# Gate products 1 and 2 of the last batch issued earlier, in other PSUM banks, with tile 1's mixes moved up

## The diff under test

Only the last batch and the tail are touched. TensorE issues gate product 1 right behind gate product 0, ahead of the turn of tile 3; gate 2 stands between the two halves of the key products, and gate 3 behind the second half. The gates' banks become rotating0, attn_bank, rotating1, rotating0. On ScalarE the high parts of tile 1's mixes come ahead of the copy of turn 2, and the tanh of gates 0 and 1 on either side of the copy of turn 3; on GpSimd the low parts of tile 1 come ahead of tile 2's edge and tile 3's reciprocal root.

```diff
--- before.py
+++ after.py
@@ -163,7 +163,7 @@
         bank_of.update({use: spare[name] for use, name in SPARE_BANKS.items()})
 
         first_query_bank = {("query", m): bank for m, bank in enumerate((probs_bank, attn_bank, rotating[0], rotating[1]))}
-        tail_bank = {("gate", t): rotating[t % 2] for t in range(QT)}
+        tail_bank = {("gate", t): bank for t, bank in enumerate((rotating[0], attn_bank, rotating[1], rotating[0]))}
         tail_bank.update({(what, n): score_banks[n] for what in ("key", "value") for n in range(4)})
 
 
@@ -733,6 +733,7 @@
 
                     pe.wait_ge(read["value"], b * QT)
                     gate(b, 0, range(MATMULS), tail_bank).then_inc(done["gate"], 1)
+                    gate(b, 1, range(MATMULS), tail_bank).then_inc(done["gate"], 1)
                 use("query", 0)
                 use("query", 1)
                 use("turn2", 3)
@@ -760,9 +761,6 @@
                 made[what](f, n, range(MATMULS), tail_bank).then_inc(done[what], 1)
 
 
-            pe.wait_ge(read["proj"], NB * QT)
-            tail("gate", 1)
-
             pe.wait_ge(scores_biased, NB * QT * G)
             for half in range(2):
 
@@ -773,10 +771,12 @@
                                  lambda s, c: mixed_key[:, s, c, tokens])
                     if half == 1:
                         mm.then_inc(done["key"], 1)
-            for t in range(2, QT):
-
-                pe.wait_ge(read["gate"], f * QT + t - 1)
-                tail("gate", t)
+
+                if half == 0:
+                    pe.wait_ge(read["proj"], NB * QT)
+                else:
+                    pe.wait_ge(read["gate"], f * QT + 1)
+                tail("gate", 2 + half)
             for t in range(QT):
 
                 pe.wait_ge(act_low, f * CT + t + 1)
@@ -996,13 +996,23 @@
                 after((split_x_high, 3))
                 mix_key_high(b, 0)
                 mix_gate_high(b, 0)
+                if last:
+                    mix_key_high(b, 1)
+                    mix_gate_high(b, 1)
                 turn2_out(b, 2)
-                mix_key_high(b, 1)
-                mix_gate_high(b, 1)
+                if not last:
+                    mix_key_high(b, 1)
+                    mix_gate_high(b, 1)
                 mix_key_high(b, 2)
+                if last:
+                    mix_gate_high(b, 2)
+                    gate_out(b, 0, tail_bank)
                 turn2_out(b, 3)
+                if last:
+                    gate_out(b, 1, tail_bank)
                 mix_key_high(b, 3)
-                mix_gate_high(b, 2)
+                if not last:
+                    mix_gate_high(b, 2)
                 mix_gate_high(b, 3)
 
 
@@ -1018,9 +1028,6 @@
             with act.Fori(1, NB - 1) as b:
                 batch(b, True, False)
             batch(NB - 1, True, True)
-            gate_out(NB - 1, 0, tail_bank)
-            gate_out(NB - 1, 1, tail_bank)
-
             def tail_relu(m):
                 act.wait_ge(done["key"], (NB - 1) * CT + m + 1)
                 if m < 2:
@@ -1491,9 +1498,12 @@
                 rstd2_of(b, 2)
                 after((rstd1_of, None), (split_x_low, 3))
                 mix_low(b, 0)
+                if last:
+                    mix_low(b, 1)
                 edge(b, 2)
                 rstd2_of(b, 3)
-                mix_low(b, 1)
+                if not last:
+                    mix_low(b, 1)
                 difference(b, 2)
                 edge(b, 3)
                 difference(b, 3)
```

## The computation

```python
def ffn(x, W_r, W_k, W_v, mu_r, mu_k):            # x: layer norm of the residual stream
    x_prev = jnp.concatenate([jnp.zeros((B, 1, C), x.dtype), x[:, :-1, :]], axis=1)
    xr = mu_r * x + (1.0 - mu_r) * x_prev           # mixed_gate
    xk = mu_k * x + (1.0 - mu_k) * x_prev           # mixed_key
    r = jax.nn.sigmoid(jnp.einsum('btc,dc->btd', xr, W_r))      # gate products
    k = jnp.einsum('btc,dc->btd', xk, W_k)                      # key products
    k_act = jnp.square(jax.nn.relu(k))
    return r * jnp.einsum('btc,dc->btd', k_act, W_v)            # value products

x = x + jnp.tanh(g_xattn[0]) * attention(layernorm(x), ctx_1024, ...)
x = x + jnp.tanh(g_ffn[0]) * ffn(layernorm(x), ...)
```

## The kernel as it stood

| what | before |
|---|---|
| time, median of 3 runs | 1329.17 us (1328.59 to 1329.61) |
| the profiled execution's own time | 1330.07 us |
| its span in the profile | 1328.3 us |
| TensorE (PE) busy | 1287.4 us, 97% |
| VectorE (DVE) busy | 1067.3 us, 80% |
| ScalarE (ACT) busy | 838.1 us, 63% |
| GpSimd (POOL) busy | 786.9 us, 59% |
| mean granted TensorE clock | 0.995 |

### Profiler output for the unedited kernel

The page is one execution under the profiler, slowest core; times in us unless marked ns, Lnnn a source line. Parts: engine busy times, 40 slices in busy tenths (PEclk is TensorE's granted clock), DMA queues, the critical chain, the costliest instruction groups (busy, mean ns, idle before and its releaser), DMA issues.

```text
span 1328.3 us, 30833 instructions
## 1 busy us (share of the span) xinstructions
PE 1287.4 (97%) x9848; PEld 1047.3 (79%) x9848; DVE 1067.3 (80%) x2830; ACT 838.1 (63%) x2866; POOL 786.9 (59%) x731
## 2 busy tenths in 40 slices
PE   6999799999999999999999999999999999999998
PEld 6888587878777887777778777778788787878877
DVE  5648688888888888888878888888888888888864
ACT  4327476584839576584948667584948667584932
POOL 0003666666676766666676766667676666667651
PEclk9999899999999999999999999999999999999999
DMA  7763302222030402213040312213040312212000
GB/s 247 249 177 106 95 2 81 79 72 87 32 127 0 126 32 72 86 59 99 17 141 0 105 54 72 86 46 113 8 150 0 88 70 72 86 41 78 10 25 32
DMA packets 75280, 103.72 MB, mean 78 GB/s; under 512 B 26864, under 2 KB 33008, under 8 KB 75248
## 3 DMA queue, kind: packets, MB, share of 16 engines
q1 hardware_dynamic: 75248, 103.31, 25.0%
HBM read 78.62 MB, written 24.67 MB: 78 GB/s over the span
## 4 chain that ended last, share of the span: by engine, by line
PE 79%; DVE 9%; issue 5%; DMA 4%; POOL 1%; ACT 0%; DVEq 0%; POOLq 0%; SPq 0%; ACTq 0%
PE rotating L479 56%; PE score_bank L545 5%; PE attn_bank L649 4%; PE score_bank L479 4%; PE probs_bank L638 4%; PE attn_bank L638 3%; DMA rstd_row<-rstd_scratch 3%; PE score_bank L561 1%; DVE gated L1181 1%; DVE probs L1106 1%; DVE norm L1154 1%; DMA rstd_scratch<-rstd 1%; DVE stats L1142 1%; DVE attn_t L1125 1%; DVE mix_k L1164 1%
## 5 line engine op out<-in xcount | busy, mean ns | idle before, releaser
L856 ACT ACTIVATE probs<-probs,neg_max 128x120 f32<-128x120 f32 x1024 | 390.9, 389 | 6.3 <-DVE neg_max L1110 6.2
L1410 POOL TENSOR_TENSOR probs<-probs,recip 128x960 f32<-128x960 f32 x128 | 232.0, 1813 | 177.7 <-DVE recip L1121 177.7
L1106 DVE SCALAR_TENSOR_TENSOR probs<-mask_in,score_bank 128x120 f32<-128x120 f32 x1024 | 213.8, 271 | 25.2 <-PE score_bank L545 23.8
L479 PE MATMUL rotating<-w_proj,attn_t 128*128 128x512 f32 x768 | 196.7, 406 | 9.9 <-DVE attn_t L1125 9.9
L856 ACT ACTIVATION_READ_ACCUMULATOR probs<-probs,neg_max 128x1 f32 x1024 | 198.4, 194 | 0.0
L479 PE MATMUL rotating<-w_gate,mixed_gate 128*128 128x512 f32 x768 | 194.0, 398 | 0.5 <-POOL mixed_gate L1440 0.5
L479 PE MATMUL rotating<-w_value,xt_or_act 128*128 128x512 f32 x720 | 180.9, 400 | 0.0
L479 PEld LDWEIGHTS rotating<-w_proj,attn_t 128*128 128x128 f32 x768 | 143.5, 192 | 46.8 <-issue 15.7
L479 PE MATMUL rotating<-mixed_key,w_key 128*128 128x512 f32 x720 | 178.8, 397 | 0.0
L479 PE MATMUL rotating<-xt_or_act,w_query 128*128 128x512 f32 x744 | 177.3, 394 | 0.0
L1110 DVE TENSOR_REDUCE neg_max<-probs 128x4 f32<-128x480 f32 x256 | 167.2, 653 | 8.8
(11 more groups left out here) (121 smaller groups left out, 2204.1 us busy)
## 6 DMA issues: line engine op xcount, KB each, us to landing
x_again<-in_x_dram SPq DMA_DIRECT2D x64, 256.0 KB, 2.8
xt_raw<-in_x_t_dram SPq DMA_DIRECT2D x16, 1024.0 KB, 7.8
xs<-in_x_dram SPq DMA_DIRECT2D x64, 256.0 KB, 5.0
out_dram<-gated SPq DMA_DIRECT2D x64, 256.0 KB, 2.0
rstd_row<-rstd_scratch SPq DMA_DIRECT2D x16, 256.0 KB, 5.3
value_scratch<-gated SPq DMA_DIRECT2D x16, 240.0 KB, 2.8
mask_in<-in_mask_dram SPq DMA_DIRECT2D x16, 240.0 KB, 2.8
keys_t<-key_scratch SPq DMA_DIRECT2D x16, 240.0 KB, 4.7
```

The lines of the kernel that those rows point to most:

```text
L479: mm = pe.matmul(bank, stationary(a, c), moving(b, c), start=(i == 0), stop=(i == MATMULS - 1))
L856: e = act.activation(probs[:, t % 2, head, :], probs[:, t % 2, head, :], ACT.Exp, bias=neg_max[:, t % 2, head:head + 1], accum_out=sums[:, ...
L1106: z = dve.scalar_tensor_tensor(out=probs[:, t % 2, head, :], in0=neg_dist[:, t, :], scalar=SLOPES[head], in1=score_banks[j][:, g * NK:(g + ...
L1410: pool.tensor_tensor(part, part, recip[:, t % 2, heads].unsqueeze(2).to_broadcast((P, H // 2, NK)), ALU.mult)\
```

## Timing with the edit

The edit hardly moved the run time (-0.19%).

| | before | after |
|---|---|---|
| time, median of 14 runs each | 1330.95 us (1328.59 to 1332.78) | 1328.85 us (1325.80 to 1330.55) |
| the profiled execution's own time | 1330.07 us | 1327.02 us |
| its span | 1328.3 us | 1325.2 us |
| TensorE busy | 1287.4 us | 1285.7 us |
| mean granted TensorE clock | 0.995 | 0.997 |

The ratio after to before is 0.9981, 95% interval 0.9973 to 0.9990: about 2.5 us faster, between 1.3 and 3.6 us. The three runs of before that were known ahead of the change had a median of 1329.17 us; over all 14 it is 1330.95 us. 1328.85 us lies above the upper end of the forecast range, 1327.7 us.

The account below looks back on a forecast made before the run. TensorE's unbroken chain from the second half of the key products to the value products was taken to set the end. Waits of 4.4 us plus 1.6 us of clock, less about 2 us, gave about 4 us: 1325.2 us, between 1323.3 and 1327.7.

Parts of the forecast that it names:

- the clock's 1.6 us: Second half of the key products: filling the gap ahead of it returns up to 1.6 us, 7.50 us against the first's 5.91.
- part of the slow clock would stay: Last batch on TensorE: the net of about 4 us comes with part of the slow clock still there.
- The sum over TensorE's waits: Last batch on TensorE: gates 1 and 2 fill waits of 2.06, 0.49 and 1.88 us, 4.4 us in all.
- 2 us given back: Last batch: later start of turn 2 and gate 0, plus gate 2's wait, together cost about 2 us.
- the last tile's chain end about when it did: Last tile's turn, difference, mixes and low parts: with gate 1 ahead of its turn, they end about when they do now.
- the start of turn 2 and gate 0: Tile 1's low parts on GpSimd overlap VectorE's work there, putting 0.7 to 1.2 us on this start.
- the wait in front of gate 2: Between the halves of the key products: gate 2 waits some 1 us for tile 2's low part.
- the three operations that were to be slowed: VectorE's second mix of tile 1, normalisation of tile 2 and finish before gate 0, overlapped by tile 1's low parts on GpSimd.
- the time would end slower: Overlap delays the last tile's mixes about 3 us more than gate 2 hides, clock low again: about 1330.5 us; chance 0.04.
- faster by over 0.2%: Whole kernel's time: faster by over 0.2%, chance 0.77; within 0.2% had 0.19.

## Looking back

### Why the forecast had the direction and not the size

In this part the closing stretch is the time from the start of the last attention projection on TensorE to the start of the value products; the second half is that of the key products.

**The main cause of the measured outcome.** The change makes the kernel about 2.5 us faster (ratio 0.9981, 0.9973 to 0.9990), because one gate product of 2.75 us no longer stands between the second half of the key products and the value products. In the kernel before the start of that half is set by the last tile's chain (turn, copy, edge, difference, mixes, low part) and not by TensorE's load: it comes 19.9 to 20.0 us into the closing stretch in all four traces of that kernel, though the first half ended 1.4 to 1.6 us later in three of them. In both traces of the change it comes at 20.4 us, right behind gate 2; the last tile's chain ends 0.2 to 0.3 us before that. Behind it stand 11.3 us before (second half, gates 2 and 3: 1313.12 - 1301.81) and 8.5 us after (second half, gate 3: 1311.77 - 1303.26). So 2.8 us are saved behind that point and 0.4 us are lost in front of it: 2.4 us, the value products at 31.3 us against 28.9 us. From there to the end both kernels take 15.1 to 15.2 us. For the 0.4 us the trace shows this: the copy of the last turn stands behind one more cast and a tanh on ScalarE, and behind it on GpSimd's list stands tile 2's gate part, which gate 2 waits for. In the last tile's own chain VectorE's mix for the keys also takes 3.16 us and not 2.15 beside two subtractions of GpSimd. The timeline of all engines, of the kernel before, with the copy of the last turn and the low part of the last tile:

```profile
1292.35 0.58 ACT L880 COPY xn2t<-probs_bank 128x512 f32<-128x512 f32 x1
...
1299.05 1.26 POOL L1437 TENSOR_TENSOR mixed_key<-square,mixed_key 128x512 fp32r<-128x512 f32 x1
```

and of the change, with the tanh ahead of that copy:

```profile
1293.59 0.59 ACT L909 ACTIVATE gated<-rotating 128x512 f32<-128x512 f32 x1
1294.07 0.58 ACT L880 COPY xn2t<-probs_bank 128x512 f32<-128x512 f32 x1
...
1300.02 1.33 POOL L1444 TENSOR_TENSOR mixed_key<-square,mixed_key 128x512 fp32r<-128x512 f32 x1 [1.41 <-ACT mixed_key L885]
```

The copy of the last turn starts 11.9 us after the start of the last projection before (1292.35 - 1280.43) and 12.9 us after (1294.07 - 1281.20). The low part of the last tile ends at 19.9 us before (1299.05 + 1.26) and 20.2 us after (1300.02 + 1.33). Most of the delay is won back in this chain, as GpSimd makes tile 2's gate part while VectorE is still at that mix, and not behind it. That gate part ends at 1297.31 + 1.31 = 1298.62, gate 2 starts at 1298.76 after a wait of 1.44 us and runs up to the second half at 1301.60. So about half of the 0.4 us is the chain's and the rest gate 2's end behind it.

**The step that failed: the clock's 1.6 us.** The forecast read 7.50 us for the second half of the key products in one trace, with a granted clock of 0.59 in its first 3.8 us, against 5.91 us for the first half, and added up to 1.6 us for a filled gap. This is a term of the sum that was mis-sized: up to 1.6 us was forecast, and against the usual trace it is worth nothing. The forecast said that part of the slow clock would stay, but its 4 us are 6.0 less 2, with the whole 1.6 us in them. In that trace it was there and went away: the closing stretch fell by 3.8 us, close to the forecast of 4. But three further traces of the same kernel have the slow stretch on gate 1, behind the 2.05 us wait for the last normalised tile (4.57, 4.42 and 4.37 us instead of 2.97). There TensorE ends its first half 1.4 to 1.6 us later, waits 0.3 to 0.6 us instead of 1.88, and starts the second half at the same point of the stretch. In these three of four executions the slow clock costs the kernel before nothing, so taking it away gives nothing. 3.8 less 1.4 (32.7 - 31.3) is the 2.4 us. The forecast took one execution's clock for a property of the kernel.

**The sum over TensorE's waits.** It counted 4.4 us of waits to be filled and 2 us given back. By the first pair of traces it is 4.43 us and 1.99 us, nearly exact. The sum holds as bookkeeping, but the same 2.4 us come out for another reason than that each filled wait is a gain. The forecast rightly had the last tile's chain end about when it did (19.9 us before, 20.2 after), and didn't say that this end fixes the start of the second half; that its sum of waits came out is in part luck. With gate 1 put in front of the last turn, and gate 2 left behind the keys, the 2.06 and 0.49 us vanish and 3.08 us stand in front of the second half; the time did not change (ratio 1.0003, 0.9994 to 1.0012). That wait belongs to the chain of the last tile, and work is worth moving only to where it leaves the path behind that chain. The one trace of this kernel had a closing stretch of 30.5 us, 0.8 us under the usual one of before: the last tile's chain ended 0.7 us earlier, and no product ran slow. It was the fastest of the 11 executions, 2.6 us under their median, and four of the others had a mean granted clock of 0.994 against its 0.997. So a slow stretch behind the 3.08 us wait may take the 0.8 us back in others of them; that is not shown, and the interval of the times (0.8 us faster to 1.6 us slower) leaves it open.

**Why gate 1 had to move too.** With gate 2 alone between the halves the kernel was 1.5 us faster by the ratio (0.9989, 0.9980 to 0.9997), less than the whole change by 1.0 us in the middle of two intervals that overlap. Its trace shows where the rest is: gate 1 took 4.52 us at a clock of 0.61 behind the wait of 2.06 us, and as gate 2 now filled the gap that used to hide this, the second half started at 22.2 us instead of 20.4. Gate 1 in front of the turn leaves waits of 0.55 and 1.44 us, and in both traces of the change no product of this stretch ran slow. That it never does is not shown: the two had mean granted clocks of 0.997 and 0.996, and four of the 14 timed executions 0.995, as all four traces of before. The change with tile 1's mixes put back had a wait of 3.08 us ahead of gate 1, gate 1 at 4.39 us, and a closing stretch of 31.1 us; its time was between the same and 2.3 us faster (0.9992, 0.9983 to 1.0000). The moved mixes are what keeps that wait away. Without the slow clock behind the wait its stretch would have been 29.4 us, by an estimate from its rows (1.7 us shorter), so it is the clock that makes the wait dear.

**What was given back.** The forecast had 0.7 to 1.2 us for the start of turn 2 and gate 0, and about 1 us for the wait in front of gate 2. From the last projection's start gate 0 begins at 3.15 us before and 4.01 us after, 0.9 us later, and gate 2 waits 1.44 us. The reason held in the main: of the three operations that were to be slowed, tile 1's second mix takes 3.66 us and not 2.62, where two subtractions begin beside it and not one, and the finish, the last step of a tile's output, 1.48 us and not 0.75; the normalisation of tile 2 takes 0.53 us, as before, but starts later. The Trainium skill, page GPSIMD Engine Reference, section 1. Specifications, says that GpSimd shares its SBUF interfaces with VectorE, with contention for instructions with two SBUF inputs. The mixes have two, and the 3.66 us against 2.62 agree.

**The time itself.** 1325.2 us was forecast from a median of 1329.17 us over three runs; the median of 14 is 1330.95 us. The last projection began between 1280.4 and 1283.8 us in ten traces whose products up to there are the same, so one run or three say little about a microsecond. The result, 1328.85 us, lies above the range of 1323.3 to 1327.7 us. Of the 3.65 us between forecast and result, 1.8 us are this base, and the rest, 1.9 us, is the gain of 4.0 us that was forecast against 2.1 us by the medians, most of it the clock's term. The direction was right, and that the time would end slower was rightly held unlikely; faster by over 0.2% had 0.77, and the ratio came out at 0.19%, with an interval that lies on both sides of that mark.

**The clock's place.** In ten traces of six kernels the slow stretch of these last products was in two places or absent. It was behind the first wait, on gate 1, in six of them: three of the kernel before, gate 2 moved alone, the mixes put back, and the kernel before with eight unread matmuls added between the halves (1331.97 us, ratio 1.0002, 0.9994 to 1.0011). That last one was to show what filling the gap alone does to the clock, and as gate 1 was slow ahead of it (4.57 us), it doesn't. The stretch was behind the second wait in one trace of before, and absent in three: both of the change, and the one with a wait of 3.08 us in front of the second half. The Trainium skill, page TensorE: Matmul & The Clock Gate, Part 1, says that the window over which TensorE's activity is watched is free-running and doesn't reset when the kernel starts, so that the same kernel has now more and now fewer slow matmuls. The traces agree in that the place changes from one execution of the same program to the next: gate 1 (4.57 us) in one, the keys (7.50 us) in another; what sets it no trace here shows.

### What to carry to other kernels

Find the moment on the busiest engine that another engine's chain sets, and count the work that stands behind it: moving 2.75 us of independent work from behind that moment to in front of it gave 2.4 us here; filling the waits in front of it alone gave nothing that could be measured. Before a slow clock in one trace is put into the sum, look at a second and a third trace of the same kernel, and ask whether a later wait already hides it. A wait that hides a slow stretch also stops hiding it once it is filled, as when gate 2 alone was moved, so look at the two together.

### What the runs showed of the hardware

Behind a wait of TensorE of 2.05 us, a turn of 0.63 us and a wait of 0.50 us the granted clock was at its lower level, 0.50 or 1.2 instead of 2.4 GHz, in three traces of the kernel before and in two of others; in a fourth trace of the kernel before it stayed at full clock there and fell behind the next wait, of 1.88 us. The product that ran slow, 12 matmuls of 512 columns, took 4.37 to 4.57 us instead of 2.97, at a mean clock of 0.60 in the trace where it took 4.57. Behind a wait of 3.08 us the slow clock was missing in one trace and there in another.

VectorE's scalar_tensor_tensor on two SBUF tensors loses most of the time in which a subtraction of GpSimd runs beside it: four of them took 1.14 us with GpSimd idle, 2.15 us beside one subtraction of 1.29 us, of which 1.2 us fell beside them, and 3.16 us beside two, with 2.5 us beside them. That is about 0.8 us lost for each microsecond of overlap. A normalisation, with one SBUF tensor, took 0.54 us alone, and 1.25 and 1.48 us beside subtractions of GpSimd of 1.04 and 1.26 us.
